# A fused Mamba and ternary feed-forward layer on 8 cores: row pipeline, sign work, residual, last products and slot order rearranged

**Profile.** How to read it: one execution, slowest core, us unless ns; L and a number is a source line. 1 busy time by engine, 2 the same in 40 slices (tenths; PEclk the granted TensorE clock), 3 DMA queues, 4 the chain that set the end, 5 groups by cost and what they waited for, 6 DMA issues and landing times.

```text
span 5489.9 us, 64096 instructions; the slowest of 8 cores (5384.1 to 5489.9 us)
## 1 busy us (share of the span) xinstructions
PE 4812.8 (88%) x21504; PEld 2117.0 (39%) x21504; DVE 4206.0 (77%) x2421; ACT 3300.6 (60%) x3068; POOL 565.7 (10%) x925
## 2 busy tenths in 40 slices
PE   4677696777888879999999999999999998999988
PEld 2233242333333334343444444444444444444333
DVE  5555445666688769989989989999999988999740
ACT  3444446777799859969969836546546433464322
POOL 0001010000000010010010010010110111101122
PEclk9888798888999989999999999999999999999777
DMA  5556588898987886796796473453453489635688
GB/s 148 115 124 127 110 176 212 198 212 199 199 233 231 233 220 208 220 251 207 223 247 211 139 211 121 132 137 108 136 147 120 136 174 198 151 113 145 142 161 127
DMA packets 328640, 946.90 MB, mean 172 GB/s; under 512 B 47872, under 2 KB 113152, under 8 KB 318592
## 3 DMA queue, kind: packets, MB, share of 16 engines
q0 software_dynamic: 132480, 422.64, 36.5%
q1 hardware_dynamic: 195840, 520.16, 30.7%
HBM read 787.33 MB, written 268.04 MB: 192 GB/s over the span
## 4 chain that ended last, share of the span: by engine, by line
PE 51%; DMA 20%; ACT 13%; issue 8%; DVE 7%; SPq 1%; ACTq 0%; DVEq 0%; POOL 0%; POOLq 0%
PE PG L829 45%; DMA guf<-early 6%; DMA zsp<-stage 5%; PE PY L879 5%; DMA dnf<-early 4%; ACT early L1208 3%; ACT dA L1273 2%; DMA outT<-early 1%; DMA outT<-stage 1%; ACT L1225 1%; DVE xb L1024 1%; DVE xb L1029 1%; ACT L1273 1%; DVE mid L993 1%; ACT early L1252 1%
## 5 line engine op out<-in xcount | busy, mean ns | idle before, releaser
L829 PE MATMUL PG<-big,ring 128*128 128x512 bf16 x18144 | 4203.9, 391 | 299.5 <-ACT stage L1218 132.2
L829 PEld LDWEIGHTS PG<-big,ring 128*128 128x128 fp8e4 (+1 forms) x18144 | 1803.4, 100 | 2591.6 <-issue 677.4
L1029 DVE TENSOR_TENSOR_SCAN xb<-dA,xb 128x2048 bf16<-128x2048 f32 x512 | 2262.4, 4419 | 462.6 <-ACT dA L1273 461.8
L1273 ACT ACTIVATE dA<-mid,a_sb 128x2048 f32<-128x2048 bf16 x512 | 1023.4, 2000 | 30.8 <-DVE xb L1029 26.0
L1038 DVE TENSOR_TENSOR xb<-xb,tab 128x2048 bf16<-128x2048 bf16 x512 | 623.1, 1217 | 0.1
L879 PE MATMUL PY<-xb,identb 128*128 128x512 bf16 x2048 | 530.2, 387 | 81.4 <-DVE xb L1038 80.6
L1239 ACT ACTIVATE stage<-PG 128x512 f32<-128x512 f32 (+1 forms) x176 | 125.1, 711 | 754.8 <-PE PG L829 556.7
L1225 ACT ACT_TABLE_LOAD x256 | 328.4, 1283 | 359.9 <-PE PG L829 357.6
L1208 ACT ACTIVATE early<-early 128x1024 fp8e4<-128x1024 f32 x384 | 395.4, 1045 | 193.0 <-DMA dnf<-early 101.3
L1024 DVE TENSOR_TENSOR xb<-mid,tab 128x2048 bf16<-128x2048 bf16 x384 | 464.5, 1210 | 5.9 <-DVE mid L1008 5.9
L1273 ACT ACT_TABLE_LOAD x320 | 410.6, 1283 | 7.6 <-DVE xb L1029 1.9
(11 more groups left out here) (81 smaller groups left out, 1808.8 us busy)
## 6 DMA issues: line engine op xcount, KB each, us to landing
early<-wgu SPq DMA_DIRECT2D x256, 512.0 KB, 6.7
ring<-guf POOLq DMA_DIRECT2D x256, 512.0 KB, 5.0
ring<-win POOLq DMA_DIRECT2D x128, 512.0 KB, 8.6
early<-wd SPq DMA_DIRECT2D x128, 512.0 KB, 6.1
ring<-dnf POOLq DMA_DIRECT2D x128, 512.0 KB, 6.2
guf<-early SPq DMA_DIRECT2D x256, 128.0 KB, 7.0
mid<-xsp SPq DMA_DIRECT2D x64, 512.0 KB, 7.2
outT<-stage POOLq DMA_DIRECT2D x128, 256.0 KB, 6.8
```

The source lines that it names most:

```text
L829: mm = e.matmul(out, w[:, o + k * 128:o + (k + 1) * 128], rhs[k], start=(k == 0), stop=(k == len(rhs) - 1))
L1029: e.tensor_tensor_scan(xb[:, g % 4, :], dA[:, g % 2, :], xb[:, g % 4, :], 0.0, ALU.mult, ALU.add).then_inc(S["scan"], 1)
L1273: e.activation(dA[:, g % 2, :], delta[:, i % 2, :], AF.Exp, scale=a_sb[:, i % KDI, s:s + 1]).then_inc(S["exp"], 1)
```

**Timings so far.**

| | before |
|---|---|
| median of 3 runs | 5473.32 us |
| profiled execution | 5491.46 us, span 5489.9 us |
| TensorE matmul busy | 4812.8 us (88%) |
| VectorE busy | 4206.0 us (77%) |
| ScalarE busy | 3300.6 us (60%) |
| GpSimd busy | 565.7 us (10%) |
| mean DMA rate | 172 GB/s, 946.90 MB |
| granted TensorE clock, mean of the slowest core | 0.934 |

**Computes.**

```
xn = layernorm(x)                                  # (8, 2048 tokens, 2048)
# Mamba branch, 4096 inner channels, 16 states
xs, z = split(in_proj_w @ xn)
xs = silu(causal_conv4(xs) + conv_b)
dt_lo, B, C = split(x_proj_w @ xs)                 # 128 + 16 + 16 rows
delta = softplus(dt_proj_w @ dt_lo + dt_proj_b)
h_t = h_(t-1) * exp(delta_t * A) + delta_t * B_t * xs_t
y_t = sum over states (h_t * C_t) + D * xs_t
attn = out_proj_w @ (y * silu(z))
# ternary feed-forward branch, hidden width 8192
q = clip(round(s * rms(xn)), -128, 127) / s        # one s per token
ffn = sign(W_d) @ (silu(sign(W_g) @ q) * (sign(W_u) @ q))
out = x + attn + ffn
```

**Patch.** Five things are changed.

- Rows in the x stage. Token rows alternate between two tiles instead of one tile per kind, rounding is done a step ahead, the rescale moves from ScalarE to VectorE, transposes use four PSUM banks at the start, and TensorE runs them behind an x product instead of in front. ScalarE evicts an x item one step later.
- Signs. 50 instead of 24 of the 384 pieces are made in the x stage, starting with its second step; 61 instead of 80 fall in slots 0 to 63. In the SyncE queue a slot's z store now comes ahead of its sign pieces.
- Residual. x was copied into outT in slots 3 to 63 and every output piece accumulated onto it. Now the first output piece of each place is stored plainly, and x is added by 16 accumulating DMAs during the fifth gate/up round.
- Output projection. "ob" and "oc" (16 items of 32 matmuls each, 8 to a PSUM accumulation) become one "ob" of 16 items of 64 matmuls, 16 to an accumulation; all 16 form the tail. The eighth gate/up/down round comes before the output projection.
- Slot order. In a slot TensorE runs its gemm item before the sum over states, except in the first slot of a channel block.

```diff
-EARLY_SIGNS = 24
+EARLY_SIGNS = 50
...
-for k in range(7):
+for k in range(8):
     ITEMS += ffn(k)
-ITEMS += [("oa", p, m) for p in range(2) for m in range(16)] + ffn(7)
-ITEMS += [("ob", 0, m) for m in range(16)] + [("oc", 0, m) for m in range(16)]
+ITEMS += [("oa", p, m) for p in range(2) for m in range(16)] + [("ob", 0, m) for m in range(16)]
...
+def accumulate_hooks():
+
+    out = {}
+    for e, (n, s) in enumerate(EV_LIST):
+        over = SUB_AT[n, 0 if ITEMS[n][0] == "dn" else 2 * s + 1]
+        first = next((k for k in range(4, len(ITEMS)) if DONE[k - 4] >= over), len(ITEMS))
+        out.setdefault(first, []).append(e)
+    return out
+
+
+ACCUMULATE_AT = accumulate_hooks()
...
-        d = EARLY_SIGNS + (5 * (g + 1)) // 4
+        d = EARLY_SIGNS + (g + 1) * 61 // 64
+    elif g < 97:
+        d = EARLY_SIGNS + 61 + (3 * (g - 63)) // 2
     elif g < 112:
-        d = EARLY_SIGNS + 80 + 2 * (g - 63)
+        d = EARLY_SIGNS + 110 + 2 * (g - 96)
     else:
-        d = EARLY_SIGNS + 176 + (3 * (g - 111)) // 2
+        d = 192 + (7 * (g - 111)) // 5
...
-PART_AT = {("q", t): (4, 5, 6, 7, 12, 13, 14, 15)[t] for t in range(8)}
-PART_AT |= {("n", 8 + t): (16, 17, 18, 19, 21, 22, 23, 24)[t] for t in range(8)}
-PART_AT |= {("q", 8 + t): KDI + (4, 5, 6, 7, 12, 13, 14, 15)[t] for t in range(8)}
+PART_AT = {("q", t): (5, 6, 7, 8, 13, 14, 15, 16)[t] for t in range(8)}
+PART_AT |= {("n", 8 + t): (17, 18, 19, 20, 22, 23, 24, 25)[t] for t in range(8)}
+PART_AT |= {("q", 8 + t): (33, 34, 35, 36, 39, 40, 41, 42)[t] for t in range(8)}
 PART_INDEX = {part: k for k, part in enumerate(PARTS)}
 PARTS_OF_STEP = {}
 for part, n in PART_AT.items():
     PARTS_OF_STEP.setdefault(n, []).append(part)
 BN_AT = {8: 12, 9: 13, 10: 14, 11: 15, 12: 17, 13: 18, 14: 19, 15: 20}
 MM_AT = {t: t if t < 4 else t + 4 for t in range(8)}
-MM_AT |= {8 + t: KDI + (t if t < 4 else t + 4) for t in range(8)}
-SCALE_CHAIN_AT = {3: 0, 11: 1, KDI + 3: 2, KDI + 11: 3}
+MM_AT |= {8 + t: 26 + t for t in range(8)}
+SCALE_CHAIN_AT = {3: 0, 11: 1, 29: 2, 33: 3}
 NORM_CHAIN_AT = {16: 2, 21: 3}
+NORM_CHAIN_B_AT = {21: 2, 24: 3}
+
+
+def sign_steps():
+
+    out, n = {}, 0
+    for step in range(N_X):
+        if step < 17:
+            k = 1 if 1 <= step <= 13 else 0
+        elif step in (28, 29, 30, 31, 32, 37, 38):
+            k = 1
+        else:
+            k = 0 if step < 43 else 2 if step % 2 and step < 61 else 1
+        out[step] = list(range(n, n + k))
+        n += k
+    return out, n
+
+
+SIGNS_OF_STEP, _n = sign_steps()
+assert _n == EARLY_SIGNS, _n
+FIRST_SIGNS = 13
+SECOND_SIGNS_AT = 28
...
-            b = 2 + k % 2 if k < 16 else 3
+            b = k % 4 if k < 16 else 3
             return PY[:, b * T:(b + 1) * T].bitcast(BF16)
+
+        def token_tile(part):
+
+            return xb[:, PART_INDEX[part] % 2, :]
...
-                if g < SP:
-                    signs(sign_pieces(g))
                 for k in at_slot(g - 1):
                     if ITEMS[k][0] == "z":
                         _, p, j = ITEMS[k]
                         z = z_index(k)
                         e.wait_ge(S["ze"], 2 * z + 2)
                         e.dma_start(out=zsp[j][:, p * 1024:(p + 1) * 1024], in_=zs[:, z % 2, :]).then_inc(s_zst[z % 2], 16)
-                if g % 4 == 3 and g // 4 < 16:
-                    e.dma_start(out=outT[:, g // 4, :], in_=xcol[g // 4]).then_inc(S["init"], 16)
+                if g < SP:
+                    signs(sign_pieces(g))
...
-                elif kind == "ob":
-                    dst, src = ring[:, n % 4, 0:1024], wo[m, 1][:, 0:1024]
                 else:
-                    dst, src = ring[:, n % 4, 0:1024], wo[m, 1][:, 1024:2048]
+                    src = wo[m, 1]
                 e.dma_start(out=dst, in_=src).then_inc(s_w[n % 4], 16)
 
             def accumulate(x):
 
                 m, c, w = ev_place(x)
+                dst = outT[:, m, c * T:(c + w) * T]
                 e.wait_ge(S["ev"], x + 1)
-                if x == 0:
+                if EV_BEFORE[x] is None:
+                    e.dma_start(out=dst, in_=stage_of(x)).then_inc(s_acc[x % 2], 16)
+                else:
+                    stored(e, s_acc, EV_BEFORE[x])
                     e.wait_ge(S["init"], 16 * KD)
-                if EV_BEFORE[x] is not None:
-                    stored(e, s_acc, EV_BEFORE[x])
-                e.dma_start(out=outT[:, m, c * T:(c + w) * T], in_=stage_of(x), accum_op=ALU.add).then_inc(s_acc[x % 2], 16)
-
+                    e.dma_start(out=dst, in_=stage_of(x), accum_op=ALU.add).then_inc(s_acc[x % 2], 16)
+
+            def add_residual(m):
+
+                stored(e, s_acc, EV[INDEX["dn", 3, m], 0])
+                e.dma_start(out=outT[:, m, :], in_=xcol[m], accum_op=ALU.add).then_inc(S["init"], 16)
...
-                for s in range(2):
-                    if n >= 4 and (n - 4, s) in EV:
-                        accumulate(EV[n - 4, s])
+                for x in ACCUMULATE_AT.get(n, []):
+                    accumulate(x)
+                if kind == "gu" and a == 4 and m % 2 == 0:
+                    add_residual(m // 2)
...
-                if k >= 2:
-                    e.wait_ge(S["te"], k - 1 if k < 16 else k)
-                src = xntok if kind == "n" else xqtok
+                if k >= 4:
+                    e.wait_ge(S["te"], k - 3 if k < 16 else k)
+                src = token_tile(PARTS[k // 2])
...
-                if kind == "ob":
-                    return [x_slot(s // 2, 8 * (s % 2) + k) for k in range(8)]
-                own = [x_slot(2, 7 * s + k) if s < 2 else yc2[:, 7 * (s - 2) + k, :] for k in range(7)]
+                own = [yb1[:, k, :] if s == 1 else x_slot((0, 3, 1, 2)[s], k) for k in range(15)]
...
-                todo = [2 * PART_INDEX[part_] + h for part_ in PARTS_OF_STEP.get(n - 1, []) for h in range(2)]
+                todo = [2 * PART_INDEX[part_] + h for part_ in PARTS_OF_STEP.get(n, []) for h in range(2)]
                 for k, (nn, s) in enumerate(subs_now(n)):
                     if n == 0 and k == 2:
                         for b in range(8, 16):
                             transposes(b)
-                    for b in todo[k:k + 1]:
-                        transposes(b)
                     part(nn, s)
+                    if k == 0:
+                        for b in todo[:1]:
+                            transposes(b)
                 if n >= 2:
                     x_proj(n - 2)
+                for b in todo[1:]:
+                    transposes(b)
             x_proj(N_X - 2)
-            x_proj(N_X - 1)
             for n in at_slot(-1):
                 for nn, s in subs_now(n):
                     part(nn, s)
+            x_proj(N_X - 1)
             for q in range(4):
                 dt_proj(0, q)
             for g in range(G + 1):
                 i, q = g // HS, g % HS
-                if g >= 2 and (g - 2) % HS == 0:
-                    states_sum(g - 2)
-                if g >= 1 and (g - 1) % HS != 0:
+                if g >= 1 and q == 0:
                     states_sum(g - 1)
                 if 1 <= q <= 4 and i + 1 < KDI:
                     dt_proj(i + 1, q - 1)
                 for n in at_slot(g):
                     for nn, s in subs_now(n):
                         part(nn, s)
+                if q > 0:
+                    states_sum(g - 1)
...
+            def write_tile(part):
+                k = PART_INDEX[part]
+                if k >= 2:
+                    e.wait_ge(S["tr"], 2 * k - 2)
+                return token_tile(part)
+
+            def norm(tt):
+
+                e.wait_ge(S["nch"], 3 * (tt // 4) + 1)
+                e.tensor_scalar(write_tile(("n", tt)), xr_all[:, tt % 8, :], stt(2, tt), stt(7, tt),
+                                ALU.mult, ALU.add).then_inc(S["xn"], 1)
+
+            def round_rows(tt):
                 t = tln[tt % 2]
                 e.wait_ge(S["tq"], tt + 1)
                 e.tensor_scalar(t, t, MAGIC, MAGIC + 127.0, ALU.add, ALU.min).then_inc(S["q1"], 1)
+
+            def quantize(tt):
                 e.wait_ge(S["q1"], tt + 1)
-                if tt > 0:
-                    e.wait_ge(S["tr"], 2 * PART_INDEX["q", tt - 1] + 2)
-                e.tensor_scalar(xqtok, t, MAGIC - 128.0, MAGIC, ALU.max, ALU.subtract).then_inc(S["q2"], 1)
+                q = write_tile(("q", tt))
+                e.tensor_scalar(q, tln[tt % 2], MAGIC - 128.0, MAGIC, ALU.max, ALU.subtract).then_inc(S["q2"], 1)
+                e.wait_ge(S["q2"], tt + 1)
+                e.tensor_scalar(q, q, stt(5, tt), None, ALU.mult).then_inc(S["rq"], 1)
...
-            def rescale(tt):
-                e.wait_ge(S["q2"], tt + 1)
-                e.activation(xqtok, xqtok, AF.Copy, scale=stt(5, tt)).then_inc(S["rq"], 1)
...
-                for part_ in PARTS_OF_STEP.get(n - 1, []):
-                    for h in range(2):
-                        evict_transposed(2 * PART_INDEX[part_] + h)
                 if n == KDI + 2:
```

(176 more changed lines are left out.)

8 lines of the change are left out of this document (1 added, 7 removed).

**Predicted.** TensorE was taken to set the pace except in three places. From 5473 us, minus 100 (x stage), 130 (z stage), 50 (remaining slots) and 50 (end) gave 5143, put at 5150 us, range 5030 to 5300.

**After the run.** Faster: a run takes 7.4% less time than it did.

The changed kernel took 5126.83 us (median of 4 runs, 5042.46 to 5711.5) against 5456.81 us (median of 4, 5418.66 to 6030.76): a ratio of 0.9263, 95% interval 0.9152 to 0.9374, so some 400 us faster.

The account below looks back on a forecast made before the run.

Parts of the forecast that it names:

- the x stage: Stage up to near 830 us: pipelined rows should remove most of TensorE's 235.2 us wait at transposes; gain counted as 100 us.
- the other three: Remaining forecast gains: 130 us in the z stage, 50 us in the remaining slots, 50 us at the end.
- a DMA floor in the x stage: x stage: DMA 0.94 busy without transposes, 26 more sign pieces add some 85 us of traffic, so gain 100 us, not 235.
- The z stage: 830 to 1530 us: z store ahead of signs and about a fifth less traffic cut TensorE's 121.1 us eviction wait; gain 130 us.
- The order in the slot: Remaining slots: gemm item in front gives VectorE's product time and readies ScalarE's evictions sooner; TensorE nearly full, so 50 us.
- the second reason of the forecast: Remaining slots: the gemm item in front lets ScalarE's evictions be ready sooner; part of the 50 us term.
- The end: Groups of 16 matmuls halve output pieces per matmul and waits for accumulating DMAs; fewer waits and some clock give 50 us.
- The way to the other side: Slots bound by VectorE gain nothing, longer low-clock tail +150 us, early signs crowd out x gain: 5600 us; 0.02 slower by over 2%.

**Why the prediction was right, and where one of its steps failed.**

I forecast 5150 us from 5473, a ratio of 0.941; the measured ratio is 0.926, and the time, 5126.83 us, lies in the range of 5030 to 5300. That this median lies 23 us from the forecast is partly luck: the two fastest times are 5042 and 5043 us, close to the lower end of the range. By the medians of the cores 415 us went, where 330 were forecast. The difference lies in one term of the sum, the x stage: it gave 199 us instead of 100, while the other three together gave some 35 less than forecast.

- **Main cause: the rows of the x stage.** TensorE had stood idle for 235.2 us before its transposes, waiting for token rows, and stood 45.2 us after; the time to the first scan fell from 858 to 659 us. The kernel before with the new row work alone reached its first scan at 647 us and took 5241 to 5299 us, 0.9666 of the time before, with every later stage within 6 us of what it was. By the medians of the cores that is 215 of the 415 us, about half of the whole gain.
- **The step that failed: a DMA floor in the x stage.** The term was mis-sized, 100 us forecast and 199 measured. I cut a wait of 235 us down to a gain of 100, because in a stretch without transposes the DMA engines were 0.94 busy at 192 GB/s, and 26 sign pieces (17 MB) were added. The floor is not there. The changed kernel moved 132 MB to its first scan (664 us at 199 GB/s), the kernel with the row work alone 115 MB (652 us at 176 GB/s): by the medians of the cores, 17 MB more came with 12 us more, not 85. And in the first 100 us, at the same busy share of 0.94, the engines moved 239 GB/s (the last two figures of this window of core 2 after; those before are the busy us of each engine and the clock):

```profile
0.00:100.00 100.00, 58.64 (x329) 29.43 (x335) 74.50 (x95) 44.58 (x54) 10.20 (x23) 0.91 0.94 239
```

  The busy share said how long packets were open, not how many more bytes would fit.
- **What inside the row work does it.** The forecast named the rescale of the quantized rows on ScalarE (168 us of the 235 ended with it), and it is one part. With the rescale back on ScalarE the first scan started at 708 us, with the first eight of each tile's sixteen transposes back in front of the product at 709, with the second token tile made useless at 667. So two parts cost about 50 us each when undone, the tile hardly any; the other half of the gain comes with what no run took apart (rounding a step ahead, later evictions, four PSUM banks, four row tiles loaded ahead of the constants at the start, the other eight transposes) or only when both parts are missing. The rescale took 32.1 us for 16 tiles on ScalarE, 12.1 us on VectorE. The Trainium skill, "Trainium Architecture — The Big Picture", section "The five engines, in one table", advises against simple arithmetic on ScalarE, VectorE being up to about three times faster for an element; these rows agree, with a factor of 2.65.
- **The clock helped a little.** The x stage's granted clock rose from 0.87 to 0.95 of 2.4 GHz when its waits went, and TensorE's busy time there fell by some 30 us for the same work (590.9 us before, 560.1 us with the row work alone, 2868 matmuls each).
- **The z stage (slots 0 to 63), 130 us forecast, 107 measured** (138 on the slowest core of each run). The forecast gave no prices to its three causes: the z stores ahead of the sign pieces in the SyncE queue, fewer sign pieces, no copy of x. With the copy of x put back into the slots these 64 slots took 600 us instead of 547 and the kernel 5107 to 5129 us; with the z store put back behind the sign pieces they took 571 and the kernel 5082 in one time. So the copy of x was the larger cause (53 us in the stage, some 75 in all), the order of z stores and sign pieces the smaller (24 and some 40). The copies stood in the SyncE queue too, ahead of later z stores, so their bytes and their place in it are not told apart. The 19 sign pieces that left this stage were not tried by themselves; some 30 of the 107 us are open. Here a high DMA share did go with a longer stage, unlike in the x stage: 15 MB more came with 48 us more on the slowest core of each profile, at 217 instead of 208 GB/s.
- **The order in the slot, 50 us forecast, 43 measured** (5083 to 5091 us with the sum over states back in front; the wait for VectorE's product 136.3 us instead of 41.6). The gain sits in the last 256 slots, where VectorE was busy for 724 of 750 us (3750 to 4500 us of the changed kernel), and not where ScalarE's evictions were late, the second reason of the forecast: putting it back moved slots 0 to 63 by 6 us and slots 64 to 255 by 1.
- **The end, 50 us forecast, 13 to 35 measured** (one time of 5142 us with the old end and the copy of x, against 5107 to 5129 with the copy alone). That 512 matmuls leaving the slots and entering the tail nearly cancel was about right: the slots from 64 on lost 174 us and the tail gained 86, and in that 88 are the slot order's 43 and what the copy of x cost behind slot 64. But the low clock that I counted was that of two cores: 0.77 on core 7 and 0.79 on core 6, whose tails took 186 and 185 us, against 0.88 to 0.95 and 168 to 177 us on the other six. Core 1 did the same work at 0.93 in 173 us, 13 less than core 7, with TensorE busy for 134 us instead of 159 and idle for 39 instead of 27. Core 1's tail:

```profile
5211.20:5384.10 172.90, 133.52 (x578) 56.63 (x576) 9.17 (x4) 36.87 (x36) 38.46 (x50) 0.93 0.89 135
```

ScalarE's groups there, in the same stretch, show what TensorE's idle time came from, for TensorE waited 22.2 us for these evictions:

```profile
L1239 ACT ACTIVATE early<-PG 128x1024 f32<-128x1024 f32 x18 | 18.4, 1024 | 34.6 <-DMA outT<-early 32.3 <-PE PG L829 2.3
L1239 ACT ACTIVATE stage<-PG 128x1024 f32<-128x1024 f32 x18 | 18.4, 1024 | 90.8 <-DMA outT<-stage 90.8
```

After, with one output piece for 32 matmuls instead of 16, ScalarE still waits for the accumulating DMAs (123 us), but TensorE waits for ScalarE's evictions for 3.7 us only (4783 to 5040 us):

```profile
L861 PE MATMUL PG<-big,ring 128*128 128x512 bf16 x738 | 174.6, 388 | 10.4 <-DMA big<-ygsp 6.0 <-ACT stage L1283 3.7
```

- **The way to the other side did not come.** It asked that the slots gain nothing from the 512 matmuls that leave and that the tail run at the low clock. Each slot block lost time (1534 to 1477 us for slots 256 to 447), and the longer tail ran at a clock of 0.96, at 0.25 us for each product instead of 0.36 on the slowest core and 0.34 on core 1.

**What to carry to other kernels.**

A wait on the pacing engine can be worth nearly its full length, and a little more where the clock had fallen with it: here 190 us less of it gave 199 us, 164 of them idle time and some 30 the clock. Do not cut it down by a floor that only a DMA busy share near one suggests; compare the bytes moved in two runs. Put work that waits for another engine behind a product that waits for none, and move light arithmetic off the engine whose queue it stands in; here undoing each cost about 50 us. Copies that could be done at any time (a residual, an initial value) belong outside the stretches where DMA traffic and its queue are full (moving one out gave some 75 us here), and stores that free a buffer belong ahead of bulk work in the same queue (some 40 us).

**What the runs showed of the hardware that was not expected.**

- The same DMA busy share went with very different rates: 0.94 at 192 GB/s and 0.94 at 239 GB/s on one core each. In this kernel the x stage took 12 us more with 17 MB more, the z stage 48 us more with 15 MB more.
- In the old tail, where TensorE partly waited for accumulating DMAs, about half of what a low clock cost in busy time was made up by shorter waits: at a granted clock of 0.77 TensorE was busy for 159 us of 186, at 0.93 for 134 us of 173, for the same products.
